# The row maxima of two adjacent score banks in one VectorE instruction, and the last head in two halves

### Which function is being tuned?

```python
def _L1_attn_ref(x, query_proj, key_proj, value_proj, output_proj):
    q = jnp.einsum('bnd,hkd->bnhk', x, query_proj)
    k = jnp.einsum('bnd,hkd->bnhk', x, key_proj)
    v = jnp.einsum('bnd,hvd->bnhv', x, value_proj)
    sim = jnp.einsum('bnkh,bmhk->bnhm', q, k)
    scale = jnp.asarray(1.0 / np.sqrt(KEY_DIM), dtype=sim.dtype)
    attn = jax.nn.softmax(sim * scale, axis=1)
    o = jnp.einsum('bnhm,bmhv->bnhv', attn, v)
    return jnp.einsum('bnhv,dhv->bnd', o, output_proj)
...
x = L0_attn_x
xn = _layernorm(x, axis=-1)
s = _L0_attn_ref(xn, ...)
g = _silu(_L0_ffn_ref(xn, ...))
x = x + s * g
xn = _layernorm(x, axis=-1)
s = _L1_attn_ref(xn, ...)
g = _silu(_L1_ffn_ref(xn, ...))
x = x + s * g
```

### What was edited?

One `tensor_reduce` reads two adjacent banks (128 x 2 x 512) and writes two maxima, so PSUM is laid out anew: `pq` has three banks, and the single bank `s1` is its third. The last head's scaling is done by VectorE in two halves of two key tiles, and its weighted sum follows in the same halves; the copy of the last pair of heads and its projection are split in two column halves. The strings of `ORDER` (left out here) are new on all four engines, from their start. In lane g a step `top` now stands behind every two steps `sim`.

```diff
--- before.py
+++ after.py
@@ -204,17 +204,18 @@
 
 
 def glob_steps():
-    return [("values", n) for n in range(2 * NT)] + [("sim", w, j) for w in range(H1) for j in range(4)]
+    return [("values", n) for n in range(2 * NT)] + [x for w in range(H1) for h in range(2)
+                                                            for x in (("sim", w, 2 * h), ("sim", w, 2 * h + 1), ("top", w, h))]
 
 
 def mix_steps():
     s = []
-    for w in range(H1):
+    for w in range(H1 - 1):
         s += [("scale_v", w), ("av", w)]
         if w % 2:
             s += [("o", w // 2)]
-    at = s.index(("scale_v", H1 - 1))
-    return s[:at] + [("proj_first",)] + s[at:] + [("proj",)]
+    s += [("proj_first",)] + [(n, h) for h in range(2) for n in ("scale_half", "av_half")]
+    return s + [("o_half", 0), ("o_half", 1), ("proj_half",), ("proj",)]
 
 
 def route_steps():
@@ -304,13 +305,18 @@
 }
 GLOB_MARKS = {
     "values": {"pe": ["p"], "act": ["v"]},
-    "sim": {"pe": ["s"], "dve": ["max"], "act": ["e"]},
+    "sim": {"pe": ["s"], "act": ["e"]},
+    "top": {"dve": ["max"]},
 }
 MIX_MARKS = {
     "scale_v": {"dve": ["r"], "pool": ["v"]},
     "av": {"pe": ["o"]},
     "o": {"act": ["t"]},
+    "scale_half": {"dve": ["r", "v"]},
+    "av_half": {"pe": ["o"]},
+    "o_half": {"act": ["t"]},
     "proj_first": {"pe": ["y"]},
+    "proj_half": {"pe": ["y"]},
     "proj": {"pe": ["y"], "dve": ["x"]},
 }
 FINISH_MARKS = {
@@ -401,21 +407,21 @@
 
 
 ORDER = {
...
@@ -594,10 +600,11 @@
 
         pb = ctx.enter_context(nc.psum_tensor("pb", [P, 4, 512], F32))
         bank_a, bank_b, bank_c, bank_d = (pb[:, i, :] for i in range(4))
-        pq = ctx.enter_context(nc.psum_tensor("pq", [P, 2, 512], F32))
+        pq = ctx.enter_context(nc.psum_tensor("pq", [P, 3, 512], F32))
         bank_e = pq[:, 0, :]
 
-        s_bank = [pq[:, 1, :], bank("s1")[:], bank_a, bank_b]
+        s_bank = [pq[:, 1, :], pq[:, 2, :], bank_a, bank_b]
+        s_pair = [pq[:, 1:3, :], pb[:, 0:2, :]]
         o_bank = bank("o_bank")
         turn_bank = s_bank[1]
         expert_banks = (bank_e, bank_c)
@@ -993,23 +1000,32 @@
                         if w:
                             need(pe, mix, "act", b, ("o", w // 2 - 1), "t")
                         else:
-                            need(pe, mix, "act", b - 1, ("o", H1 // 2 - 1), "t")
+                            need(pe, mix, "act", b - 1, ("o_half", 1), "t")
                     need(pe, mix, "pool", b, ("scale_v", w), "v")
                     for j in range(4):
                         last = mm(o_bank[V1 * (j % 2):V1 * (j % 2) + V1, :], vsc[:, w % 2, j, :], exps[w % 4][:, j, :],
                                   start=(w % 2 == 0 and j < 2), stop=(w % 2 == 1 and j >= 2))
                     last.then_inc(GE, 1)
-                elif kind in ("proj_first", "proj"):
-                    half, early = kind == "proj", H1 // 2 - 1
-                    need(pe, mix, "act", b, ("o", early if half else early - 1), "t")
-                    if not half:
-                        if b:
-                            need(pe, mix, "dve", b - 1, ("proj",), "x")
-                        else:
-                            need(pe, post[1], "dve", B - 1, ("qk", 3), "r")
-                    for p in (early,) if half else range(early):
-                        last = mm(bank_d, wo1[:, p, :], o1T[:, p, :], start=(p == 0), stop=bool(half))
+                elif kind == "av_half":
+                    need(pe, mix, "dve", b, ("scale_half", s[1]), "v")
+                    for j in (2 * s[1], 2 * s[1] + 1):
+                        last = mm(o_bank[V1 * (j % 2):V1 * (j % 2) + V1, :], vsc[:, (H1 - 1) % 2, j, :], exps[(H1 - 1) % 4][:, j, :],
+                                  start=False, stop=bool(s[1]))
                     last.then_inc(GE, 1)
+                elif kind == "proj_first":
+                    need(pe, mix, "act", b, ("o", H1 // 2 - 2), "t")
+                    if b:
+                        need(pe, mix, "dve", b - 1, ("proj",), "x")
+                    else:
+                        need(pe, post[1], "dve", B - 1, ("qk", 3), "r")
+                    for p in range(H1 // 2 - 1):
+                        last = mm(bank_d, wo1[:, p, :], o1T[:, p, :], start=(p == 0), stop=False)
+                    last.then_inc(GE, 1)
+                elif kind in ("proj_half", "proj"):
+                    h = int(kind == "proj")
+                    part = slice(256 * h, 256 * h + 256)
+                    need(pe, mix, "act", b, ("o_half", h), "t")
+                    mm(bank_d[:, part], wo1[:, H1 // 2 - 1, :], o1T[:, H1 // 2 - 1, part], start=False, stop=True).then_inc(GE, 1)
 
 
             def route_does(b, s):
@@ -1242,7 +1258,8 @@
                     n = s[1]
                     need(act, glob, "pe", b, s, "p")
                     if n == 0:
-                        need(act, mix, "pool", b - 1, ("scale_v", H1 - 1), "v")
+                        need(act, mix, "dve", b - 1, ("scale_half", 1), "v")
+                        need(act, mix, "pool", b - 1, ("scale_v", H1 - 2), "v")
                         if b == 0:
                             need(act, setup, "dve", 0, ("tab", 1), "t")
                     A(vrow[:, n // 2, 512 * (n % 2):512 * (n % 2) + 512], s_bank[n % 2], ACT.Copy).then_inc(GA, 1)
@@ -1253,10 +1270,10 @@
                         if w >= 4:
                             need(act, mix, "pe", b, ("av", w - 4), "o")
                         elif b:
-                            need(act, mix, "pe", b - 1, ("av", H1 - 4 + w), "o")
+                            need(act, mix, "pe", b - 1, ("av", H1 - 4 + w) if w < 3 else ("av_half", 1), "o")
                         else:
                             need(act, turn[1], "pe", B - 1, ("tk", NT - 1), "t")
-                    need(act, glob, "dve", b, s, "max")
+                    need(act, glob, "dve", b, ("top", w, j // 2), "max")
                     A(exps[w % 4][:, j, :], s_bank[c % 4], ACT.Exp, bias=nmax[:, c % 8:c % 8 + 1],
                       accum_out=rsum[:, w % 4, j:j + 1]).then_inc(GA, 1)
 
@@ -1267,6 +1284,10 @@
                     p = s[1]
                     need(act, mix, "pe", b, ("av", 2 * p + 1), "o")
                     A(o1T[:, p, :], o_bank[:], ACT.Copy).then_inc(GA, 1)
+                else:
+                    part = slice(256 * s[1], 256 * s[1] + 256)
+                    need(act, mix, "pe", b, ("av_half", 1), "o")
+                    A(o1T[:, H1 // 2 - 1, part], o_bank[:, part], ACT.Copy).then_inc(GA, 1)
 
 
             def expert_does(b, s):
@@ -1446,7 +1467,7 @@
                         need(dve, setup, "dve", 0, ("tab", l), "t")
                     need_tile(dve, turn, "pe", l, b, t, ROW_SETS, "tk", "t")
                     need(dve, f, "act", b, ("k", t), "sq")
-                    src = pq[:].rearrange("p k (h d) -> p k h d", d=DH)
+                    src = pq[:, 0:2, :].rearrange("p k (h d) -> p k h d", d=DH)
                     cos, sin = (tab[:, l, i, t, :, :].unsqueeze(2).broadcast_to([P, 2, HEADS, DH]) for i in range(2))
                     V.tensor_tensor(l_c.rearrange("p (k h d) -> p k h d", k=2, d=DH), src, cos, ALU.mult).then_inc(FV, 1)
                     need_tile(dve, qkv, "pool", l, b, t, ROW_SETS, "rot", "add")
@@ -1556,11 +1577,11 @@
 
             def glob_does(b, s):
                 kind, GV = s[0], glob.sem["dve"]
-                if kind == "sim":
-                    _, w, j = s
-                    c = 4 * w + j
-                    need(dve, glob, "pe", b, s, "s")
-                    V.tensor_reduce(nmax[:, c % 8:c % 8 + 1], s_bank[c % 4], X, ALU.max, negate=True).then_inc(GV, 1)
+                if kind == "top":
+                    _, w, h = s
+                    c = 4 * w + 2 * h
+                    need(dve, glob, "pe", b, ("sim", w, 2 * h + 1), "s")
+                    V.tensor_reduce(nmax[:, c % 8:c % 8 + 2], s_pair[h], X, ALU.max, negate=True).then_inc(GV, 1)
 
 
 
@@ -1570,10 +1591,20 @@
                     w = s[1]
                     if w >= 2:
                         need(dve, mix, "pool", b, ("scale_v", w - 2), "v")
-                    else:
-                        need(dve, mix, "pool", b - 1, ("scale_v", H1 - 2 + w), "v")
+                    elif w == 0:
+                        need(dve, mix, "pool", b - 1, ("scale_v", H1 - 2), "v")
                     need(dve, glob, "act", b, ("sim", w, 3), "e")
                     V.reciprocal(rinv[:, w % 4, :], rsum[:, w % 4, :]).then_inc(GV, 1)
+                elif kind == "scale_half":
+                    w, at = H1 - 1, slice(2 * s[1], 2 * s[1] + 2)
+                    need(dve, mix, "pe", b, ("av", w - 2), "o")
+                    need(dve, mix, "pool", b, ("scale_v", w - 2), "v")
+                    need(dve, glob, "act", b, ("sim", w, 2 * s[1] + 1), "e")
+                    V.reciprocal(rinv[:, w % 4, at], rsum[:, w % 4, at]).then_inc(GV, 1)
+                    need(dve, mix, "dve", b, s, "r")
```

(22 more changed lines are left out.)

### What does the profiler show before the change?

The page is one execution under the profiler, slowest core; times in us unless marked ns, Lnnn a source line. Parts: engine busy times, 40 slices in busy tenths (PEclk is TensorE's granted clock), DMA queues, the critical chain, the costliest instruction groups (busy, mean ns, idle before and its releaser), DMA issues.

```text
span 444.6 us, 7593 instructions; the slowest of 8 cores (437.2 to 444.6 us)
## 1 busy us (share of the span) xinstructions
PE 388.3 (87%) x2747; PEld 204.1 (46%) x2747; DVE 324.0 (73%) x655; ACT 307.0 (69%) x695; POOL 161.2 (36%) x157
## 2 busy tenths in 40 slices
PE   1789989889999888978867788999999998999996
PEld 1356546554556555324344654446435432722232
DVE  3788999978898988587692334977778741688973
ACT  2338667589468769457762554998886898799881
POOL 1365665612277441035448401531412110137210
PEclk9889999989999999999998699999999999999999
DMA  7960000000000000000007664471656310133101
GB/s 240 323 168 2 1 0 2 2 1 2 0 1 2 1 1 1 1 0 2 0 1 183 190 193 116 118 263 59 181 162 184 111 63 0 35 115 103 51 1 47
DMA packets 19781, 32.58 MB, mean 73 GB/s; under 512 B 6016, under 2 KB 12288, under 8 KB 19616
## 3 DMA queue, kind: packets, MB, share of 16 engines
q1 hardware_dynamic: 16560, 21.21, 16.2%
q0 software_dynamic: 3184, 10.88, 7.9%
HBM read 22.78 MB, written 9.31 MB: 72 GB/s over the span
## 4 chain that ended last, share of the span: by engine, by line
PE 39%; DVE 22%; ACT 18%; issue 13%; POOL 7%; DMA 1%; DVEq 0%; POOLq 0%; ACTq 0%
PE pb L742 16%; PE o_bank L742 11%; PE pq L742 5%; DVE nmax L1563 3%; ACT ex L1260 3%; PE s L742 3%; ACT wqkv L1260 2%; POOL scratch L1749 2%; PE pb L865 2%; DVE stat L1484 2%; POOL scratch L1733 2%; ACT scratch L1181 1%; DVE scratch L1451 1%; PE s L835 1%; ACT scratch L1190 1%
## 5 line engine op out<-in xcount | busy, mean ns | idle before, releaser
L1777 POOL TENSOR_TENSOR vsc<-vrow,rinv 128x256 f32<-128x256 f32 x32 | 20.4, 639 | 102.5 <-DVE rinv L1576 65.3
L1563 DVE TENSOR_REDUCE nmax<-pb 128x1 f32<-128x512 f32 x64 | 42.5, 680 | 9.3 <-PE pb L742 8.5
L1181 ACT ACTIVATE scratch<-pb,stat 128x128 f32<-128x128 f32 x128 | 36.7, 378 | 12.3 <-DVE stat L1484 12.3
L742 PE MATMUL pq<-wqkv,vrow 128*128 128x512 f32 x64 | 37.5, 687 | 5.6 <-DVE scratch L1455 2.9
L1563 DVE TENSOR_REDUCE nmax<-pq 128x1 f32<-128x512 f32 x32 | 21.8, 682 | 14.3 <-PE pq L742 14.3
L1733 POOL TENSOR_TENSOR scratch<-scratch 128x1024 f32<-128x1024 f32 x11 | 25.9, 2356 | 16.2 <-DVE scratch L1455 16.2
L1743 POOL COPY vb<-va 128x512 f32<-128x512 f32 x12 | 7.8, 651 | 65.4 <-ACT va L1163 65.4
L742 PE MATMUL o_bank<-ex,vsc 128*64 128x512 f32 x128 | 31.0, 605 | 0.2
L1190 ACT ACTIVATE scratch<-pb 128x512 f32<-128x512 f32 x32 | 19.2, 599 | 12.0 <-PE pb L865 12.0
L742 PE MATMUL pb<-vb,scratch 128*64 128x65 f32 x256 | 21.4, 227 | 6.8 <-ACT scratch L1190 4.3
L742 PEld LDWEIGHTS pb<-vb,scratch 128*64 128x64 f32 x256 | 17.3, 137 | 18.3 <-issue 14.5
(11 more groups left out here) (346 smaller groups left out, 1043.9 us busy)
## 6 DMA issues: line engine op xcount, KB each, us to landing
parts_store<-side SPq DMA_DIRECT2D x8, 384.0 KB
qs<-parts_store SPq DMA_DIRECT2D x16, 192.0 KB
ks<-parts_store SPq DMA_DIRECT2D x16, 192.0 KB
parts_store<-side SPq DMA_DIRECT2D x8, 256.0 KB
network<-in_network SPq DMA_DIRECT2D x2, 789.0 KB, 13.7
wqkv<-in_wqkv SPq DMA_DIRECT2D x2, 768.0 KB, 11.6
w_global<-in_global SPq DMA_DIRECT2D x1, 1280.0 KB, 18.8
parts_store<-side SPq DMA_DIRECT2D x8, 128.0 KB
```

The source lines that it names most:

```text
L742: return pe.matmul(o, l, r, start=start, stop=stop, skip_group_check=True)
L1181: last = A(prob[u % 2][:, r, :], sims[:, P * r:P * r + P], ACT.Exp, bias=top[:, r:r + 1])
L1563: V.tensor_reduce(nmax[:, c % 8:c % 8 + 1], s_bank[c % 4], X, ALU.max, negate=True).then_inc(GV, 1)
L1777: G.tensor_tensor(vsc[:, w % 2].rearrange("p (m a) d -> p m a d", a=2), vrow[:, m:m + 2, 2 * V1 * p:2 * V1 * (p + 1)].rearrange("p m (a d) ...
```

### What were the times without the change?

| | before |
|---|---|
| time, median of 3 runs | 446.78 us (444.81 to 450.54) |
| the profiled execution | 446.51 us |
| its span on the slowest core (core 3) | 444.6 us |
| spans of the 8 cores | 437.2 to 444.6 us |
| TensorE busy | 388.3 us, 87% |
| VectorE busy | 324.0 us, 73% |
| ScalarE busy | 307.0 us, 69% |
| GpSimd busy | 161.2 us, 36% |

### What was expected?

The prediction took TensorE as the limit in the stretch of the score maxima (155.7 us busy of 161). It summed 446.8 - 1.7 (TensorE idle time) - 0.5 (halved end) = 444.6 us, with a range of 439 to 451.

### Did it help?

The kernel now needs 3.3% more time.

The changed kernel takes 460.22 us (median of 4 runs, 459.52 to 460.9) against 446.68 us before: a ratio of 1.033 (95% interval 1.031 to 1.036), 13.5 us slower. The profiled execution took 460.9 us; its slowest core is core 1.

What follows compares the result with a forecast made beforehand.

Steps and rivals of the forecast that it cites:

- The price of a paired maximum: VectorE's score maxima: 128 reductions of about 0.681 us become 64 pairs, each about 1.21 us instead of 1.36.
- nearly 10 us off VectorE: Saving over the whole kernel from paired maxima on VectorE, less four small multiplications taken over from GpSimd.
- Hardly any of it is on the path: In the stretch of the 128 maxima VectorE already has slack, so its saving can only shorten TensorE's 5.3 us idle time.
- 1.7 us to be won from TensorE's idle time: In the stretch of the score maxima, the part of TensorE's 5.3 us idle time taken as gain, with the new order.
- The ring: One round of a pair of score banks: 1.2 + 1.3 + 0.45 + 0.25 = 3.2 us, fitting TensorE's 3.6 us per head.
- the way to a slower kernel: Other ScalarE and VectorE work stretches the round past TensorE's head by 0.3 us in each of 32 heads: about 456 us.
- The new order, priced as part of a gain of 1.7 us: The engines' new order of work, counted only within the 1.7 us taken off TensorE's idle time among the score maxima.
- The last head in halves: At the kernel's end, copy of o_bank (0.61 us) and last projection (1.14 us) overlap by halves: about 0.5 us less.
- 0.3 + 0.3 + 0.6 us: Forecast time at the kernel's end for the halved, overlapping copy and last projection, instead of 1.75 us.

### Why was the prediction wrong?

**The outcome and its main cause.** The kernel became 13.5 us slower, 460.2 us against 446.7. The larger part lies in the attention of the second layer: with the old order of work put back ahead of it and all else kept, the kernel still took 455.2 us, 9.6 more than before beside it. The main cause there is that a paired maximum ties two score banks together on a ring with little slack: score, maximum, exponential, bank free again. With the pairing alone, in the old order, the kernel took 483.7 us, 37 us more than before. The bare wait shows it without any new instruction: with two single maxima in the pair's place, the kernel took 451.2 us as long as each exponential waited for its own maximum, and 473.5 us when the first waited for the second one too. The new order repairs most of this by keeping the weighted sum out from between the two scores of a pair (it stands there in 3 of 64 pairs, in 17 in the old order), but not for nothing. With two single maxima in the pair's place and an undivided last head, the kernel in the new order took 455.6 us, 9.3 us above before; the paired instruction and the halves add 4.6 us to that. So the 13.5 us are about 5 ahead of the attention, which belong to the new order, about 4 in the first sequence, which come without the paired instruction, and 4.6 that come with it.

**The price of a paired maximum (about 1.21 us): right.** Measured 1.217; the maxima fell from 86.1 to 77.9 us. The "nearly 10 us off VectorE" did not follow: its busy time over the kernel stayed at 324 us.

**"Hardly any of it is on the path", and 1.7 us to be won from TensorE's idle time: the gain never came.** The prediction took TensorE as the limit (155.7 us busy of 161) and let a faster VectorE shorten the 5.3 us of idle time. The idle time rose to 12.3 of 171 us. That the shorter maxima were worth little agrees with this, but no run made them shorter without tying two banks together.

**The ring: this step failed.** The prediction put one round of a pair of banks at 3.2 us, against 3.6 us of TensorE work per head, and concluded that it fits. The durations were fair, but the sum treated the round as free to start at any time. Each engine takes its work in a fixed order, so the second score of a pair can stand behind a 1.94 us weighted sum, and the pair's maximum then waits for it, although the first score has long been ready. In the old order the second sequence took 78.4 us for 16 heads, 4.9 us a head, where 56.2 us had been 3.5 a head; in the new order it takes 60.2 us, 3.8 a head. The prediction did name this as the way to a slower kernel, through other work between the steps, at 0.3 us in each of 32 heads, 9.6 us in all, and 456 us. The mechanism was right. Its size in the new order is 0.25 us a head in the second sequence and 4.6 us in all for the pairing and the halves, about half of the 9.6; that the kernel still went past 456 us is the loss ahead of the attention, which the prediction did not have. It gave everything slower by over 2% a chance of 0.06, and the range ended at 451.

**The new order, priced as part of a gain of 1.7 us: this step failed too.** Nothing in the prediction looks at the order of work ahead of the attention. With the old order put back there and all else kept, the changed kernel took 455.2 us, 5.0 us less. In that stretch stands a VectorE subtraction of two SBUF tiles that took 3.75 us instead of 0.69 beside a GpSimd operation of 2.35 us. It does so on all eight cores of both kernels with the new order there, and takes 0.69 us where the old order is. The Trainium skill, "SBUF — State Buffer", section "Who interferes with whom", states that a VectorE instruction with two SBUF inputs contends with a GpSimd instruction that reads SBUF; the trace agrees that the two collide. How much of the 5.0 us is this collision is not shown. It is the same on every core, while with the old order put back the first maximum came 2.8 to 4.9 us earlier on the four cores of the first die and 0.2 to 3.5 us earlier on those of the second.

**The first sequence: about 4 us, cause open.** With two single maxima in the pair's place and the new order the first sequence took 112.8 us on core 7 and 113.1 on core 1, against 109.7 and 109.0. Two single maxima in the pair's place in the old order took 114.2 us there on both cores. So the late start of the first maximum, which comes with any pairing, is large enough for these 4 us; that it is the cause, and not another part of the new order, was not separated.

**The last head in halves: right in kind, too large.** Forecast 0.5 us, measured 0.2. The first half of the copy takes 0.39 us against 0.61 for the whole, and that is all that is saved: the projection takes 1.15 us in halves and 1.14 whole, and both halves come after the first half of the copy. The prediction's 0.3 + 0.3 + 0.6 us left one of the two halves of the projection out; with 1.14 us for both, its own terms give 1.4 us instead of 1.75, a gain of 0.3. The times with and without the halves, both with the pairing in the old order, are 483.9 and 483.7 us.

### What carries over to other kernels?

Before merging two instructions that sit between a producer and a consumer, write down what each half may start on and what it releases, and count how often the in-order streams put other work between the two halves; compare that with the slack of the ring, not with the load of the engine that gets faster. Here the merge was made on an engine with slack; the 8.2 us that it saved there never reached the kernel's time, and the waits grew. When a change comes with a new order of work, run the old instructions in the new order and the new instructions in the old one, and cut the time at a few fixed events: here that alone showed about a third of the loss in a stretch without a single score maximum.

### What did the runs show of the hardware?

- A VectorE subtraction of two SBUF tiles of 128x512 took 3.75 us instead of 0.69 beside a GpSimd operation of 2.35 us and ended 0.56 us after it. By the record the VectorE instruction had started 0.84 us ahead of that operation, while GpSimd was issuing an indirect DMA; 0.76 us into the same kind of issue, with no GpSimd operation behind it, it took 0.69. In the kernel before, the same kind of subtraction beside a GpSimd copy of 0.63 us took 0.97 us and ended 0.55 us after it. Such a collision shows in the profile as a longer instruction and not as idle time in front of it.
- Waiting can turn into more busy time through the granted clock. With the pairing alone TensorE did its work of the second sequence in 63.4 us at a mean clock of 0.91, and in 56.3 us at 1.00 with the coupled single maxima. The clock fell to 0.50 after 2 us in which TensorE was busy 0.38. The weighted sum took 3.45 us in the low stretch and 1.94 elsewhere, a ratio of 1.8. The Trainium skill, "TensorE: Matmul & The Clock Gate", section "What's actually happening", names 1.2 and 2.4 GHz as the two levels. The trace agrees: windows of 2 us show 1.00 and 0.50. The 0.71 of a longer window is then a mean of both.
- On cores 0 to 3 alone, the changed kernel has pauses of up to 7.65 us on ScalarE and 6.70 us on VectorE around 250 us, some of which the profile puts down to "remote". Their cause stays open: core 7, without them, moved as much by DMA from 235 to 270 us as core 1 (207 and 199 GB/s). On core 1 the granted clock of that stretch was 0.82, and 0.95 on core 7. Before, the stretch up to the first maximum was already 2 to 7 us longer on these cores than on the others.
